# Graph attention on one core: selections by four single-source compares, and prefix sums of a sorted unit in two halves

### What is the reference?

```python
# layer 0: edges grouped by dst, 4 heads, plus a self loop per node
e = leaky_relu(x_l[src] + x_r[dst]);  logits = einsum('ehc,hc->eh', e, att)
p = exp(logits - segment_max(logits, dst)[dst]);  alpha = p / segment_sum(p, dst)[dst]
out = segment_sum(x_l[src] * alpha[:, :, None], dst)        # then norm, elu
# layer 1: score_t[src] + score_s[dst], exp of a clipped sum, summed by src
# layer 2: 8 heads, att = sum(Q[row] * K[col]), softmax and sum by row = src
# layer 3, twice: msg = (h[src] + rel[etype]) @ Wn;  agg = segment_sum(msg, dst)
# after each layer: x = layernorm(x + layer(x))
```

### What does the change do?

`sel` of a group was one compare of 128x512 elements with two replicated sources, the numbers along a row and the slots of four tiles. It becomes four compares of 128x128 elements, each with one tensor source and one slot per partition as scalar. In the sort, `histogram` accumulates blocks 0 to 3 and 4 to 7 apart (`UD` is 4, `UG` is 8), which shortens its matmuls; `lookup` adds one matmul for each of blocks 5 to 7; and `carry` takes two additions, the second after `picked`, with `carry_hi` waiting for it.

```diff
 # histogram
-    mm = pe.matmul(ps_pre[k][:, g:UG], lo[:, b, g], replicate(hi[:, b, g], 1, UG - g),
-                   start=g == 0, stop=True, skip_group_check=True)
+    end = UD if g < UD else UG
+    mm = pe.matmul(ps_pre[k][:, g:end], lo[:, b, g], replicate(hi[:, b, g], 1, end - g),
+                   start=g in (0, UD), stop=True, skip_group_check=True)
 # lookup
+    if g > UD:
+        pe.matmul(out, lo_t[:, b, g], prefix[:, b, UD - 1], start=False, stop=False)
 # tick, VectorE
-    dve.tensor_tensor(carry[:, k, o], carry[:, k, b], prefix[:, 2 * k + b, UG - 1], ALU.add)\
-       .then_inc(sum_done[k], 1)
+    dve.tensor_tensor(carry[:, k, o], carry[:, k, b], prefix[:, 2 * k + b, UD - 1], ALU.add)\
+       .then_inc(half_done[k], 1)
     ...
 if now:
+    dve.wait_ge(half_done[k], s + 1)
+    dve.tensor_tensor(carry[:, k, o], carry[:, k, o], prefix[:, 2 * k + b, UG - 1], ALU.add)\
+       .then_inc(sum_done[k], 1)
     dve.wait_ge(sum_done[k], s + 1)
     wait_count(dve, base_done[k], s)
     dve.tensor_copy(carry_hi[:, 2 * k + o], carry[:, k, o]).then_inc(carry_hi_done[k], 1)
 # attention_pass, VectorE
-    dve.tensor_tensor(sel[:, j % 3], replicate(c.iota16[:, 0:P], 1, G),
-                      replicate(slot[:, j * G:j * G + G], 2, P), ALU.is_equal)
+    for g in range(G):
+        t = j * G + g
+        dve.tensor_single_scalar(sel[:, j % 3, g], c.iota16[:, 0:P], slot[:, t:t + 1], ALU.is_equal)
```

More of the change, by code:

```diff
@@ L212, in sort_edges @@
         zeroed = kit.sem("sort_zeroed")
+        half_done = [kit.sem(f"sort_half_done{k}") for k in (SRC, DST)]
         stepped, steps_in, steps_out, rises_done, above_done = (
```

### What does the profiler show before the change?

One profiled execution on the slowest core, in us unless ns is written; L12 is line 12 of the kernel. 1 busy time (PEld: TensorE's weight loads), 2 busy tenths in 40 slices (PEclk: granted clock), 3 DMA queues, 4 the chain that ended last, 5 costly groups with the idle time before them and its releaser, 6 DMA issues. The chain is left out here.

```text
span 7928.3 us, 112131 instructions
## 1 busy us (share of the span) xinstructions
PE 4824.9 (61%) x32954; PEld 3949.1 (50%) x32954; DVE 4476.1 (56%) x15028; ACT 2093.6 (26%) x4735; POOL 5509.0 (69%) x5311
## 2 busy tenths in 40 slices
PE   3699888576666547777756566664555556444442
PEld 2366665466656536666635555552444444333332
DVE  8999999577777653333346666665444443211113
ACT  8445444122222241111121111112222223111110
POOL 0377777577777557777757878774777774677775
PEclk9999999788888755555577766676665567555555
DMA  0022221566666436666647777772555553333333
GB/s 21 20 55 56 53 53 41 140 160 163 160 157 163 117 79 136 134 135 135 131 137 210 203 204 204 203 202 64 156 158 156 156 155 87 97 105 104 105 105 80
DMA packets 1304014, 990.39 MB, mean 125 GB/s; under 512 B 287713, under 2 KB 1192995, under 8 KB 1303411
## 3 DMA queue, kind: packets, MB, share of 16 engines
q0 software_dynamic: 183088, 352.33, 18.4%
q1 hardware_dynamic: 700995, 378.63, 17.2%
q10 hardware_dynamic: 419328, 252.26, 11.7%
HBM read 613.75 MB, written 368.79 MB: 124 GB/s over the span
## 5 line engine op out<-in xcount | busy, mean ns | idle before, releaser
L997 POOL DMA_INDIRECT l_rows<-tab,by_src x1664 | 1799.4, 1081 | 614.6 <-issue 506.6
L997 POOL DMA_INDIRECT l_rows<-tab,by_dst x832 | 973.8, 1170 | 324.8 <-issue 235.9
L997 POOL DMA_INDIRECT l3a_rows<-tab,by_dst x832 | 803.7, 966 | 297.3 <-issue 253.0
L997 POOL DMA_INDIRECT l3b_rows<-tab,by_dst x832 | 793.0, 953 | 294.4 <-issue 253.2
L715 POOL DMA_INDIRECT sorted_dst<-pay,place_i x783 | 791.6, 1011 | 274.8 <-issue 237.8
L1143 PE MATMUL l_ps_z<-l_win,l_sel_t 128*128 128x128 f32 x3328 | 752.7, 353 | 204.0 <-DMA l_rows<-tab,by_dst 177.8
L1444 PE MATMUL l3b_ps_o<-l3b_rows,l3b_sel 128*128 128x128 f32 x1664 | 425.7, 437 | 631.5 <-DMA l3b_rows<-tab,by_dst 631.5
L1143 PEld LDWEIGHTS l_ps_z<-l_win,l_sel_t 128*128 128x128 f32 x3328 | 605.7, 250 | 227.8 <-issue 185.7
L1444 PEld LDWEIGHTS l3b_ps_o<-l3b_rows,l3b_sel 128*128 128x128 f32 x1664 | 370.4, 328 | 687.0 <-issue 687.0
L1444 PE MATMUL l3a_ps_o<-l3a_rows,l3a_sel 128*128 128x128 f32 x1664 | 397.0, 413 | 492.3 <-DMA l3a_rows<-tab,by_dst 492.3
L1471 DVE TENSOR_SCALAR l3b_sel<-iota,by_dst 128x128 f32<-128x128 f16 x832 | 186.0, 303 | 859.7 <-PE l3b_ps_o L1444 856.1
(11 more groups left out here) (423 smaller groups left out, 12337.9 us busy)
## 6 DMA issues: line engine op xcount, KB each, us to landing
parts<-l_sums ACTq DMA_DIRECT2D x416, 264.0 KB
l_win<-win SPq DMA_DIRECT2D x1664, 64.0 KB
parts<-l3a_sums SPq DMA_DIRECT2D x208, 512.0 KB, 3.0
l_row<-slot_rows ACTq DMA_DIRECT2D x624, 128.0 KB, 3.3
parts<-l_sums ACTq DMA_DIRECT2D x208, 272.0 KB, 4.1
parts<-l3b_sums SPq DMA_DIRECT2D x208, 256.0 KB, 2.4
low_bc<-lo_rows SPq DMA_DIRECT2D x194, 256.0 KB
l_rows<-tab,by_src POOLq DMA_INDIRECT x1664
```

The costliest lines, as they stand in the source:

```text
L997: pool.indirect_dma_start(rows[:, q, g, :], None, table, bass.IndirectOffsetOnAxis(ap=index[:, k * G + g:k * G + g + 1], axis=0))\
```

### What were the times without the change?

| What | Value |
|---|---|
| median of three runs | 7939.99 us |
| profiled execution, and its span | 7929.98 us, 7928.3 us |
| busy PE / DVE / ACT / POOL | 61% / 56% / 26% / 69% |
| 400 to 600 us (sort): busy DVE, POOL | 198.51, 154.25 of 200 us |
| 2000 to 2400 us (attention by dst): busy DVE, POOL | 295.45, 318.01 of 400 us, 270 gathers issued |
| 4400 to 4800 us (attention by src): busy DVE, POOL | 250.91, 319.52 of 400 us, 265 gathers issued |
| mean gather on POOL, 4150 to 5300 us | 1200 ns |
| idle of POOL before a gather or a scatter | 0.30 us, put down to "issue" |

### What was expected?

GpSimd was taken to set the pace in both attention passes, with VectorE 99% busy in the sort but GpSimd the later engine there. Sum: 7940 - 94 - 104 + 25 + 8 = 7775 us, range 7680 to 7890 us.

### What happened to the run time?

Run time went down by 1.9%.

The kernel takes 7788.29 us (median; 7775.62 to 7813.48) against 7939.93 us before: ratio 0.9809, interval 0.9796 to 0.9821, 152 us less. Predicted were 7775 us. The profiled execution's span fell from 7928.3 to 7784.5 us, by 144 us.

What follows compares the result with a forecast made beforehand.

Steps and rivals of the forecast that it cites:

- What bounds the attention passes: Both attention passes: GpSimd sets the pace, 318.01 us busy and 270 issues of 0.30 us filling 2000 to 2400 us.
- The main cause: Attention passes: gathers wait until VectorE's two-source selection ends and 0.83 us more; four single-source compares should end this wait.
- Half of what the gathers by dst took over 953 ns, 94 us, goes: Attention by dst: of 0.87 us excess per group, the selection causes about half, 0.45 us x 208 = 94 us gained.
- Half of what the gathers by src took over 953 ns, 104 us, goes: Attention by src: of 1.0 us excess per group, the selection causes about half, 0.5 us x 208 = 104 us gained.
- hold nobody up: Attention passes: four single-source compares delay no gather, since in the last sum pass they stand beside gathers of 953 ns.
- 25 us taken off the gain for a tighter ring of gather buffers and tighter DMA: Attention passes: 25 us of the gain is lost as the ring and DMA become tighter.
- Plus 8 us in the sort, for the second addition of the `carry`: Sort: GpSimd's lead absorbs some 26 us and VectorE's waiting for scatters 14 us; about 8 us of added time show.
- the 47 us forecast: Sort: the second addition, with carry_hi waiting, costs VectorE about 0.24 us per unit, 47 us in 196 units.
- The prediction's way to a slower kernel: Whole kernel: remaining two-source operations hold gathers as much and the sort's 47 us show in full: 7987 us; slower, chance 0.08.

### Why was the prediction right, and where it was not?

**What bounds the attention passes: right.** The prediction held that GpSimd sets the pace in both. Its busy time and 0.30 us of issue per gather filled 399 of 400 us before and after. A shorter gather is a shorter pass, and VectorE's extra time (4476.1 us busy before, 4575.3 us after) cost nothing of itself.

**The main cause: right.** The gain comes from gathers that no longer wait for a selection with two tensor sources. Gathers by dst fell from 1170 to 1080 ns and by src, in the middle of the pass, from 1200 to 1129 ns. With the four single-source compares alone, and the sort left as it was, the kernel took 7798.4 us for 7939 us; four short compares with two sources each gave 7955 us, and gathers of 1182 and 1196 ns. So it is the second source, not the cutting into four. This agrees with the Trainium skill (SBUF — State Buffer, Who interferes with whom), by which a VectorE instruction with two SBUF inputs contends with a GpSimd instruction that reads SBUF: an indirect gather takes its row numbers from a tile there, and the one that met the selection took 1.57 us for 0.95 us.

**Half of what the gathers by dst took over 953 ns, 94 us, goes: nearly right.** The pass lost 77 us. Between 1520 and 2600 us, 166 gathers took over 1.5 us before and none after. What is left is held by the two-source products, as was expected: 140 gathers by the product with `att` (`l_prod`), 1.34 us each, and 130 by the product of values (`l_val`, rows times weights), 1.29 us each, where before 54 were held by the values, 1.16 us each.

**Half of what the gathers by src took over 953 ns, 104 us, goes: too much.** By src the pass lost 57 us. The step that failed is that four single-source compares "hold nobody up". Some sixty gathers that began during the compares were held until the product of values had ended, 2.2 us each. With the compares' source in PSUM (and f32) most of these went, and the pass took 57 us less again (1123.0 for 1180.3 us); with no compares at all it took 97 us less (1083.1 us).

The step rested on the last sum pass, where such compares stand beside gathers of 953 ns on average. That average hid it. In the trace of the kernel before, only 115 of the 832 gathers there begin during a compare. Of these, 31 that begin 0.08 to 0.13 us into one end 0.82 to 0.83 us after it: they were held, but by 0.08 us at most. Others that begin earlier in it take 0.95 us, and the compare takes up to 0.34 us for 0.28 us. The sort of the kernel before shows the same: 87 scatters between 400 and 1360 us that begin 0.09 to 0.26 us into a single-source compare of 832 elements take 1.02 us, and end 0.84 us after it. Here are one of each, the last sum pass first:

```profile
6800.76 0.93 DVE L1471 TENSOR_SCALAR l3b_sel<-iota,by_dst 128x128 f32<-128x128 f16 x4 [5.03 <-PE l3b_ps_o L1444]
6801.50 1.01 POOL L997 DMA_INDIRECT l3b_rows<-tab,by_dst  x1 [0.30 <-issue]
...
401.05 0.43 DVE L623 TENSOR_SCALAR tile_at<-wide,split 128x832 f16<-128x832 f16 x1
401.30 1.02 POOL L715 DMA_INDIRECT sorted_dst<-pay,place_i  x1 [0.31 <-issue]
```

The Trainium skill (SBUF — State Buffer, Who interferes with whom) says that a tensor_scalar with its operands in SBUF can enter a two-port mode, and that such an instruction and GpSimd then shut each other out, whichever came first, for the whole instruction. The traces agree that each shuts the other out; that the compares run in this mode, none shows. After the change, between 4100 and 5200 us, 24 gathers that began in the first 0.10 us of the four compares by src took 0.95 us, and the first compare took 0.28 to 0.32 us; beside the 33 others it took 0.25 us, and they took 1.01 us or more. By dst it is the same on a small scale: 13 gathers that began 0.06 to 0.12 us into the compares took 0.98 to 1.04 us, and none began later than 0.18 us into them. What isn't shown is why a held gather by dst and in the last sum pass gets in when one compare ends, while by src most wait for the product of values.

**25 us taken off the gain for a tighter ring of gather buffers and tighter DMA: no sign of it.** GpSimd's idle time before gathers stays at 0.30 us each (242.7 us for 796 gathers by dst), and only 0.6 us of it are put down to waiting for a free buffer. Together the passes were forecast to lose 173 us and lost 134 us, so two errors partly cancel; the sort, below, cancels another 15 us. That the sum came within 13 us of the measured 7788 us is in part luck.

**Plus 8 us in the sort, for the second addition of the `carry`: wrong in sign.** The addition does delay VectorE, 17 us at the last placing and 14 us that it no longer waits for scatters, 31 us in all, less than the 47 us forecast. But GpSimd, the later engine, ended 7 us sooner: 190 of 729 scatters between 400 and 1360 us took 1.01 us or more before, 93 of 735 after, and their mean fell from 1013 to 1001 ns. The forecast took GpSimd's time for one scatter as fixed, though it had just argued for the gathers that it depends on where VectorE's instructions fall. One addition with an unused result, put into the kernel before without any change for TensorE, gave nearly the same last scatter (1398.6 for 1398.0 us) and 7928.6 us.

**The prediction's way to a slower kernel** (the remaining two-source work holds the gathers as much, and the sort shows its 47 us) came true in neither half: the mean gather fell in both passes, and the sort's last scatter came 7 us sooner.

### What carries over to other kernels?

Where GpSimd's indirect DMAs set the pace, read the length of single gathers against VectorE's timeline: a gather that ends a fixed time after a VectorE instruction was held by it, and here a one-source form of that instruction paid even though it cost VectorE more. Don't take a one-source instruction in SBUF for harmless because the mean gather beside it is short: look at the gathers that begin during it. Look at what follows directly behind it too, since a run of such instructions can hold a gather until its end. Price every change of VectorE's order or length by what it does to the gathers' phase; here one useless addition moved the last scatter 7 us forward, and a slower compare cost 35 us in one pass and won 57 us in another.

### What did the runs show that was not expected?

- A held gather often isn't let in between instructions that follow each other closely: by dst four compares of 128 elements with two sources held it through all four (2.14 us), no less than one of 512. By src, 42 gathers were let in after the second of four such compares (1.23 us), while others waited for the product of values.
- In attention by src a gather that begins during single-source compares of SBUF data was held through them, through a difference with one source in PSUM and through the product of values, 2.40 us and more; other gathers with nearly the same start, 0.06 us into the compares, took 0.95 us, and then the first compare took 0.31 us for 0.25 us. So the one that gets in first makes the other wait; what decides it at the same start stays open.
- Once released, most held gathers take another 0.83 us: after the change, 270 of the 280 gathers by dst over 1.0 us between 1520 and 2600 us end that long after the product with `att` or the product of values. A gather that nothing holds takes 0.95 us, so one that is held for t us from its start costs t - 0.12 us more. It isn't so for all: with the compares' source in PSUM, 111 gathers by dst ended 1.18 us after the product of values. Why is open.
